# A causal mask in attention: from a select on GpSimd after the exponential to a matmul on TensorE before it

### What is the reference?

```python
def _L1_attn_ref(x, w_qkv, b_qkv, w_out, b_out):
    ...
    qkv = jnp.einsum('btc,cd->btd', x, w_qkv) + b_qkv
    q, k, v = jnp.split(qkv, 3, axis=2)
    ...
    scale = jnp.float32(1.0) / jnp.sqrt(jnp.float32(D_HEAD))
    scores = jnp.einsum('bhqd,bhkd->bhqk', q, k) * scale
    causal = jnp.tril(jnp.ones((T, T), dtype=bool))
    scores = jnp.where(causal, scores, jnp.finfo(scores.dtype).min)
    attn = jax.nn.softmax(scores, axis=-1)
    out = jnp.einsum('bhqk,bhkd->bhqd', attn, v)
    out = out.transpose(0, 2, 1, 3).reshape(B, T, C)
    return jnp.einsum('btc,cd->btd', out, w_out) + b_out
...
x = x + _L1_attn_ref(_layernorm(x, axis=-1), L1_attn_w_qkv, L1_attn_b_qkv, L1_attn_w_out, L1_attn_b_out)
```

### What does the change do?

In the causal case the pair's banks are first written by a matmul of the identity with the table `mask_k`, and the scores are accumulated on it. The select on GpSimd, its flag and its place in GpSimd's program are gone, and the products with the values wait for the exponential. The causal quad is placed 30 steps behind its first head instead of 32, where the other case had it. `mask_k` is 0 where a key is allowed and -3.0e38 elsewhere.

```diff
     def quad_at(self, s):
 
-        s -= self.LAG + (7 if self.causal else 5)
-        w = s // 4
-        return w if s % 4 == 0 and 0 <= w < self.QUADS * self.units else None
+        w = (s - self.LAG - 5) // 4
+        return w if s % 4 == 2 and 0 <= w < self.QUADS * self.units else None
...
                 self.wait_ge(eng, self.exped, g - 1)
+                if self.causal:
+                    for e in range(2):
+                        mm(ps[:, bank + e, 0:3 * P], k_.ident_b[:], k_.mask_k, stop=False)
                 for t, (st, cnt, at) in enumerate(((0, SEQ, 0), (SEQ - self.n1, self.n1, SEQ))):
                     for e in range(2):
                         rows = slice(64 * e, 64 * e + self.ROWS + PARTS)
-                        o = mm(ps[:, bank + e, at:at + cnt], kk[rows, x, t * P:(t + 1) * P], q[rows, x, st:st + cnt])
+                        o = mm(ps[:, bank + e, at:at + cnt], kk[rows, x, t * P:(t + 1) * P], q[rows, x, st:st + cnt], start=not self.causal)
                 o.then_inc(self.shifted.sem, 1)
             w = self.quad_at(s)
             if w is not None:
                 u, x = w // self.QUADS, w % self.QUADS
-                self.wait_ge(eng, self.selected if self.causal else self.exped, 2 * w + 2)
+                self.wait_ge(eng, self.exped, 2 * w + 2)
...
     def heads_gpsimd(self, eng, ch):
         G, U = self.k.nc.gpsimd, self.units
-        for s, k, i in self.steps():
-            g = self.pair_at(s)
-            if self.causal and g is not None:
-                pt = self.pt[g % 4][:, :, 0:3 * P].rearrange("p h (b c) -> p h b c", b=3)[:, :, 0:3:2]
-                self.wait_ge(eng, self.exped, g + 1)
-                G.affine_select(pt, pt, [[0, 2], [0, 2], [1, P]], ALU.is_ge, 0.0, base=0, channel_multiplier=-1).then_inc(self.selected.sem, 1)
+        for k in range(-2, U + 1):
             u = k - 1
-            if i == 0 and self.is_unit(u):
+            if self.is_unit(u):
...
             u = k + 2
-            if i == 0 and self.is_unit(u):
+            if self.is_unit(u):
```

More of the change, by code:

```diff
@@ L963, in __init__ @@
         self.mx_split, self.mx_turned, self.mx_copied = (self.sig(n, U) for n in ("mx_split", "mx_turned", "mx_copied"))
-        self.shifted, self.exped, self.selected = (self.sig(n, self.PAIRS * U) for n in ("shifted", "exped", "selected"))
+        self.shifted, self.exped = (self.sig(n, self.PAIRS * U) for n in ("shifted", "exped"))
         self.weighed = self.sig("weighed", self.QUADS * U)
```

### What does the profiler show before the change?

How to read it: one execution, slowest core, us unless ns; L and a number is a source line. 1 busy time by engine, 2 the same in 40 slices (tenths; PEclk the granted TensorE clock), 3 DMA queues, 4 the chain that set the end, 5 groups by cost and what they waited for, 6 DMA issues and landing times.

```text
span 2661.0 us, 38894 instructions
## 1 busy us (share of the span) xinstructions
PE 2024.0 (76%) x15088; PEld 1078.0 (41%) x15088; DVE 1439.0 (54%) x2439; ACT 1143.4 (43%) x2404; POOL 582.6 (22%) x743
## 2 busy tenths in 40 slices
PE   6776878787787777868689865568798865688985
PEld 2444334443344523443334433225344352434444
DVE  5553455433555345533735367654677554467745
ACT  3454244421344324543325533223476623257761
POOL 2331133200333113320035200001322020223202
PEclk9998999888999799979859876777799976679997
DMA  3000000000000000000043000000544120143402
GB/s 134 1 1 1 0 1 1 1 0 0 1 1 1 1 0 1 1 1 1 0 81 71 2 1 0 0 0 14 100 89 84 21 64 0 36 91 82 88 10 80
DMA packets 50158, 70.95 MB, mean 27 GB/s; under 512 B 4980, under 2 KB 37972, under 8 KB 49464
## 3 DMA queue, kind: packets, MB, share of 16 engines
q1 hardware_dynamic: 47416, 60.07, 10.4%
q0 software_dynamic: 2560, 8.39, 1.1%
HBM read 50.59 MB, written 16.88 MB: 25 GB/s over the span
## 4 chain that ended last, share of the span: by engine, by line
PE 60%; DVE 20%; ACT 8%; issue 6%; POOL 4%; DMA 2%; SPq 0%; POOLq 0%; DVEq 0%; ACTq 0%
PE ps L196 56%; DVE arena L1149 2%; DVE arena L569 2%; PE ps L432 2%; ACT arena L516 1%; POOL arena L671 1%; POOL arena L664 1%; DVE arena L280 1%; PE ps L1035 1%; DVE arena L642 1%; ACT arena L525 1%; ACT arena L269 1%; DVE arena L915 1%; DVE arena L917 1%; DMA arena<-scratch 1%
## 5 line engine op out<-in xcount | busy, mean ns | idle before, releaser
L196 PE MATMUL ps<-arena 128*18 128x256 f32 (+10 forms) x10088 | 716.6, 314 | 196.9 <-DVE arena L1149 47.2
L196 PEld LDWEIGHTS ps<-arena 128*18 128x18 f32 (+6 forms) x10088 | 392.7, 128 | 498.7 <-issue 167.6
L1149 DVE TENSOR_REDUCE arena<-ps 128x2 f32<-128x512 f32 (+1 forms) x640 | 397.2, 661 | 226.5 <-PE ps L196 219.9
L196 PE MATMUL ps<-arena,w_L0f 128*128 128x512 f32 (+3 forms) x800 | 354.8, 582 | 94.1 <-DVE arena L580 28.3
L1133 ACT ACTIVATE arena<-ps 128x1024 f32<-128x1024 f32 (+1 forms) x320 | 312.9, 982 | 115.2 <-PE ps L196 110.4
L516 ACT ACTIVATE arena<-ps,arena 128x128 f32<-128x128 f32 x512 | 227.4, 459 | 113.2 <-DVE arena L613 113.2
L196 PEld LDWEIGHTS ps<-arena,w_L0f 128*128 128x128 f32 (+2 forms) x800 | 152.6, 207 | 255.7 <-issue 158.4
L196 PE MATMUL ps<-arena,const 128*4 128x128 f32 (+2 forms) x1096 | 215.5, 423 | 35.9 <-ACT arena L1477 19.5
L671 POOL TENSOR_TENSOR arena<-arena 128x512 f32<-128x512 f32 x128 | 133.0, 1039 | 317.9 <-DVE arena L585 317.9
L569 DVE TENSOR_TENSOR arena<-ps,arena 128x1024 f32<-128x1024 f32 x128 | 152.6, 1219 | 64.1 <-PE ps L196 35.3
L525 ACT ACTIVATE arena<-ps 128x512 f32<-128x512 f32 x128 | 76.0, 598 | 226.8 <-PE ps L196 226.8
(11 more groups left out here) (232 smaller groups left out, 2468.9 us busy)
## 6 DMA issues: line engine op xcount, KB each, us to landing
scratch<-arena SPq DMA_DIRECT2D x40, 384.0 KB, 2.8
arena<-scratch SPq DMA_DIRECT2D x80, 192.0 KB
arena<-scratch SPq DMA_DIRECT2D x80, 128.0 KB
arena<-scratch SPq DMA_DIRECT2D x80, 88.0 KB
w_L0f<-in_L0f SPq DMA_DIRECT2D x2, 1557.0 KB, 12.2
arena<-arena SPq DMA_DIRECT2D x80, 12.0 KB
const<-in_const SPq DMA_DIRECT2D x1, 1276.0 KB, 7.6
residual<-in_x SPq DMA_DIRECT2D x1, 1024.0 KB, 4.9
```

The costliest lines, as they stand in the source:

```text
L196: return self.nc.tensor.matmul(o, lhsT, rhs, start=start, stop=stop, skip_group_check=True)
L1149: V.tensor_reduce(self.mx[k % 2][:, :, at:at + 1], ps[:, i % 2, 0:SEQ + self.n1].rearrange("p (t s) -> p t s", t=self.blocks), AXX, ALU.ma ...
```

### How fast was the old version?

| | before |
|---|---|
| median of 3 runs, us | 2656.16 (2633.31 to 2662.74) |
| profiled execution, us | 2662.74 (span 2661.0) |
| PE busy, share of the span | 2024.0 us (76%) |
| DVE busy | 1439.0 us (54%) |
| ACT busy | 1143.4 us (43%) |
| POOL busy | 582.6 us (22%) |

### Faster or slower?

The edit cost 0.62% of the run time.

The changed kernel takes 2665.36 us (median of 20 runs, 2650.3 to 2676.96) against 2650.43 us for the kernel before (20 runs in the same rounds): ratio 1.0062, 95% interval 1.0042 to 1.0084, or 16 us. Sent again on another chip it took 2666.41 us (12 runs), ratio 1.0075 (1.0049 to 1.0102, against 23 runs of the kernel before). It is slower, by somewhat more than half of what was forecast.

What follows compares the result with a forecast made beforehand. The prediction took TensorE, busy 19.24 us of 20 in the causal attention stage's middle, as the bound. Masks add 37 us, the select's removal returns 6: +31, or +15 with loads hidden; it took +28, 2684 us, range 2658 to 2706.

Steps and rivals of the forecast that it cites:

- the price of the matmuls: Causal attention stage on TensorE: 128 added mask matmuls of 384 columns at 0.27 us each, 34.6 us, 37 with half-clock pairs.
- the clock: TensorE's granted clock: the sum used the earlier trace's clock, about 8 pairs at half clock, with no term for a change.
- The 8 pairs at half clock: Pairs before 1400 us, where TensorE runs at about half clock: 2 to 3 us more for their mask matmuls.
- The term for the select: 64 GpSimd selects of 0.64 us removed: at most 4.2 us of waits back, plus 1 to 2 us at stage end.
- the tail: End of the attention stage: last products no longer wait for a select and come two steps sooner, 1 to 2 us back.
- The rival outcome, 10 us faster: Attention stage: extra matmuls fill recorded gaps, only select latency goes, 8 x 2 x 0.64 us, for 2646 us; no separate chance.
- The case of +15 us: Attention stage with TensorE's weight loads hidden: 0.16 us per mask matmul, 20 us for all 128, net +15 us.

### Why was the prediction right in kind and too large?

It forecast +28 us (2684 us, against 2656) and slower by over 1% as the likeliest outcome, with a chance of 0.52. Measured are +16.6 us between the means of 33 and 52 executions, 0.6%, an outcome to which it gave 0.43. The time itself lay inside the range of 2658 to 2706, helped by a base that was high: the 2656.16 us of before were the median of 3 runs, and 20 runs gave 2650.43.

**The main cause of the measured outcome** is the one the prediction named: 128 mask matmuls on an engine that had no time to spare. Added alone, with the select kept, they cost 26.2 +- 0.8 us when executions with equal time at half clock are compared; in the changed kernel TensorE was busy 20.00 us of 20 in the stage's middle where it had been busy 19.24. Taking the select away, without any mask in its place, gave 4.0 +- 0.6 us. Together the change costs 23.7 +- 0.5 us at equal clock.

Two steps of the sum failed, the price of the matmuls, by about 10 us, and the clock, by about 7 us.

**The first step that failed: one price for all 64 pairs.** The prediction priced each pair of masks at 0.54 us, twice the 0.27 us from the start of one such matmul to that of the next group, for all 64 pairs, with 2 to 3 us more for those at half clock: 37 us. The measured term is 26 to 28 us (26.2 beside the select; 27.7 without it, 23.7 and 4.0). Three things are in it.
- Within a unit (one sequence, 8 pairs) the price was nearly right, but for another reason. Two masks in a row take 0.43 us, as the second adds only 0.16 us; in exchange they break up a group of six matmuls that took 0.43 us into two of 0.27 us. Against a kernel with neither mask nor select, a unit grew from 16.21 to 20.29 us, 0.51 us a pair. Against the kernel before it grew by 3.46 us.
- Only 52 of the 64 pairs stand beside scores on a full engine. The last 12 come when no scores are left, and TensorE waits there for the exponentials. From the start of the last reduction of the maxima to the start of the next stage it was 21.3 us with neither mask nor select (1475.4 to 1496.6) and 23.5 us in the changed kernel (1499.3 to 1522.8): about 2.2 us for 12 pairs, where the prediction had 6.5.
- The 8 pairs at half clock were counted in the trace of before. In the first trace of the changed kernel the clock was full before the first pair, and in the second 3 or 4 pairs ran at half clock, with 0.76 us for two masks instead of 0.43: 0 to 1.3 us.

**The second step that failed: that the clock stays as it is.** The sum was worked out at the clock of the trace of before and had no term for a change of it. But the changed kernel spent 663 us at half clock on average and the one before 686, a difference of 23 +- 6 us. Among executions of one kernel each us more at half clock goes with 0.304 us more of time, so the 23 us stand for 7 us, and 23.7 less 7.1 is the measured 16.6. With the masks added and the select kept the mean clock was 0.874, nearer the changed kernel's 0.8755 than the 0.870 of before, so the select does not seem to be needed for it. That the change itself brings this about is not shown: two sets of executions of the unchanged kernel differed by as much (24 +- 10 us at half clock).

**The term for the select.** It was put at 6 us, from 4.2 us of waits for GpSimd in the trace and 1 to 2 us in the tail; 4.0 us is what taking it away gave. The reading of the waits was sound: 64 selects of 0.64 us are 41 us of GpSimd's busy time, and only a tenth of that showed in the kernel's time. The tail did give its 1 to 2 us: from the last reduction to the next stage it was 23.3 us before and 21.3 with neither mask nor select. The masks took it back, to 23.5 us.

**The rival outcome, 10 us faster,** rested on the matmuls filling gaps that the records showed as waits for issue. They did not: with the masks in place of the select a unit took 3.46 us longer, and the weight loads' recorded waits for issue from 1348 to 1525 us grew from 67.3 to 71.8 us. The case of +15 us that the prediction held beside its sum, with all weight loads hidden, came near the measured time by chance; it would have put 8 x 0.32 = 2.6 us on a unit of a kernel without masks, and 4.08 were measured.

### What carries over to other kernels?

Work taken from an engine with slack is worth only what the full engine had waited for it: 41 us of selects were worth 4 us, and the 128 matmuls that replaced them cost 26. When an instruction is put between two groups, look also at whether these ran as one group before, and count apart the iterations that run where the engine waits for others. And where TensorE's granted clock moves between its two levels, put the clock of each execution beside its time: here this brought the uncertainty of a difference from about 2 us to 0.5, and it showed a term of 7 us that no sum of durations had. Send the unchanged kernel more than once as well: two sets of it, of 12 and 23 executions, differed by 0.34% here, more than half of the effect sought.

### What was not expected of the hardware?

TensorE's granted clock stayed at half while the engine was busy without a gap. At the start of the attention stage it fell, at about 1330 us in the first trace of the kernel before, while the engine was still busy 1.1 to 1.8 us of every 2, some 8 us ahead of its wait of 10.3 us for a transfer. Once that wait was over, TensorE was recorded busy with almost no pause, and still at half clock, for about 50 us in both traces of the kernel before (until 1398 and 1401 us), for 19 and 36 us in those of the changed kernel (until 1369 and 1383), for 39 us with the masks added and the select kept, for 43 with the masks issued twice, and for 36 with neither mask nor select. The rise in the first trace of the changed kernel, and the first added mask matmuls behind it:

```profile
1366.00:1368.00 2.00, 2.00 (x7) 0.95 (x5) 0.28 (x2) 0.46 (x2) 0.91 (x4) 0.50 0.50 70
1368.00:1370.00 2.00, 2.00 (x11) 0.65 (x9) 1.30 (x3) 0.38 (x2) 1.48 (x2) 0.67 0.00 0
1370.00:1372.00 2.00, 1.88 (x11) 0.65 (x11) 1.64 (x4) 0.38 (x1) 1.85 (x3) 1.00 0.01 2
...
1374.59 0.50 PE L196 MATMUL ps<-masks_b,ident_b 128*128 128x384 bf16 x2
```

So in this trace the early rise came 5 us before the first of the matmuls that the change adds, when TensorE still ran the same program as in the kernel before; they cannot have brought it about. The Trainium skill, "TensorE: Matmul & The Clock Gate", section "What's actually happening", says that the throttled state is the default and that activity releases it. The traces agree that the clock came back while the engine was busy, but the same order of matmuls got it back at 1369 us in one trace and at 1383 in another. From 1350 to 1900 us the clock is 0.80 to 0.82 in the four traces with the added masks and 0.75 to 0.78 in the three without, and issuing the masks twice raised it no further (mean clock 0.874). Whether the change lifts the clock, by what mechanism, and why a difference lasts into stages whose code is the same, stays open.
